# Fetching one gather column in every seventh or eighth slot through SyncE, row by row

## The chip, the cores and the metric

The kernel runs on one core of one Trainium2 chip. The metric is the device time of one execution in microseconds (us). The kernel before takes 8186.28 us, the median of three runs (8181.55 to 8189.47).

## What is computed

The reference is a stack of four graph layers on 6250 nodes with 96 features and 200000 edges sorted by destination: an attention layer, two message layers with a maximum over incoming edges, two with a mean, and three with normalised sums. After each of the four, `x` becomes the layer norm of `x` plus the layer's output. The parts that matter here:

```python
# attention (one layer, 4 heads), loops included
e = leaky_relu(a_src[src] + a_dst[dst], 0.2)
e = exp(e - segment_max(e, dst)[dst])
out = segment_sum(e / denom[dst] * h[src], dst)
# maximum (two layers)
msg = x[src] @ W_msg + edge_attr @ W_edge
agg = segment_max(msg, dst)
# mean and normalised sums (five layers)
agg = segment_sum(h[src], dst)
```

Every one of these takes the row of the source node for each edge, `h[src]`.

## The kernel before

**Layout.** The edges are padded to 200704 and laid out over 128 partitions with T = 1568 consecutive edges each, so that a scan along a partition runs along edges of rising destination. A *column* is the t-th edge of all 128 partitions. Eight columns make a *slot* (S = 8), and a pass over the edges has 196 slots (SLOTS).

**Three gather passes.** Pass 0 is the attention, passes 1 and 2 are the two maximum layers (MAX_PASSES). In each, the node table lies in DRAM (`table0` with 104 columns, `table` with 96), and POOL fetches the source rows of one column with one indirect DMA of 128 rows: `gather_slot` (L452, the DMA is L455), 8 of them per slot. They land in a ring of four slots in SBUF (`CG`, seen as ROWS0 or ROWSW, RING = 4). A place of the ring is free again when ACT has stored the slot's results to `hist0` or `hist` (`hist_stored`, waited for in `gather_pass`). The later five layers need no gather: passes 1 and 2 build, beside their maximum, a matrix of edge counts with which those layers become dense products.

**A slot of the attention pass.** DVE adds the logits of the gathered rows (L1438, after the wait on `gathered`), scans for the running maximum, ACT takes the exponentials and spreads the scales, DVE multiplies and scans (L1459 to L1467), ACT copies the results back to the ring and stores them. SP has nothing to do in this pass.

**A slot of a maximum pass.** Three chains meet:

- The *edge terms*. SP loads the edge features of a slot (L578, tile EA in BUF, two buffers), PE multiplies them with the edge weights (`edge_terms`, L699: four instructions a slot, into psO).
- The *maximum*. DVE adds the gathered rows to the edge terms (L1534) and scans them in two halves (L1541). ACT spreads the resets (L958), copies the results back (L962) and stores them (L967).
- The *counts*. Each slot also holds four counting steps (CS = 4; j = 0 to 3 below). For each, DVE makes four one-hot pieces (L1500, L1503, L1506, L1509), PE multiplies them (L706, L707), and DVE adds the result of two steps earlier to a block in SBUF (`accumulate`, L1514), which SP flushes to `counts16` in DRAM (`flush`, L569, with the four addresses loaded into registers at L566).

The orders that matter are the written ones. PE's program of a slot u is the four edge-term instructions of u, after the wait on `ea_loaded`, and then the four counting steps of u. DVE takes one-hot pieces of step n, and before the third of them (L1506) it waits until step n - 2 has been counted. So in slot u, `accumulate` works at j = 0 and 1 on the last two steps of slot u - 1, and at j = 2 and 3 on the first two steps of u. SP's program of a slot is this:

```python
for u in range(SLOTS):
    if q in MAX_PASSES:
        flush(u)          # address load, then 4 x (wait acc_ready, DMA)
    if q in MAX_PASSES and u + 2 < SLOTS:
        sp.wait_ge(eterm_ready[s], ...)
        sp.dma_start(EA[:, s, :, :], ea[:, 2 * (u + 2):2 * (u + 3), :])
```

The fourth flush of slot u waits for the `accumulate` at j = 1 of slot u + 1, and the load of the edge features of slot u + 2 stands behind it.

Of the kernel before, what the change touches and what calls it, by code (L numbers as in the profile page):

```python
# [82 lines left out]
PIECES_FROM = 4  # L83
SPLIT_BITS, SPLIT_MULT, SPLIT_SHIFT = 5, 2675, 17
assert all(((e >> SPLIT_BITS) * SPLIT_MULT) >> SPLIT_SHIFT == e // T for e in range(EPAD + 1))

# [15 lines left out]
def build(nc, x, src, dst, dst_before, src_tiles, dst_tiles, edge_attr, att_W, att_src, att_dst, gat_bias, proj_WT, proj_b, ln_g, ln_b,  # L102
# [100 lines left out]
    reset_cols = reset_flat.rearrange("p (c k) -> p c k", k=K9)  # L203
    most_all = sb("most_all", [P, 1])
# [114 lines left out]
    same_copied = sem("same_copied")  # L319
    gathered = [sem(f"gathered{r}") for r in range(RING)]  # L320
# [109 lines left out]
    def _(pool):  # L430
# [31 lines left out]
        gather_slot(0, table0, ROWS0)  # L462
# [7 lines left out]
        gather_slot(1, table0, ROWS0)  # L470
# [16 lines left out]
        def gather_pass(q, tab, rows_in):  # L487

            for u in range(2 if q == 0 else 0, SLOTS):
                r, lap = u % RING, q * LAPS + u // RING  # L490
                if u >= RING:
                    pool.wait_ge(hist_stored[r], 16 * lap)
                gather_slot(u, tab, rows_in)
# [28 lines left out]
    def _(sp):  # L522
# [20 lines left out]

        def edge_pass(q):
            if q in MAX_PASSES:
                m = MAX_PASSES.index(q)
                if m == 0:
                    for c in range(2):
                        sp.wait_ge(stage_stored[c], 32)
                    sp.wait_ge(step_row_stored, 16)  # L550
                for s in range(2):
                    if q == MAX_PASSES[1]:
                        sp.wait_ge(eterm_ready[s], ITERS)
                    sp.dma_start(EA[:, s, :, :], ea[:, 2 * s:2 * s + 2, :]).then_inc(ea_loaded[s], 16)
# [92 lines left out]
    def _(pe):  # L647
# [183 lines left out]
        add_sample(0, True)  # L831
        pe.wait_ge(weights_made, 1)
# [48 lines left out]
    def _(act):  # L881
# [24 lines left out]

        def attention_pass():
# [19 lines left out]
            for u in range(SLOTS):  # L927
# [26 lines left out]
        def running_pass(f, q):  # L954
# [16 lines left out]
            for u in range(SLOTS):  # L971
# [122 lines left out]
    def _(dve):  # L1094
# [34 lines left out]
        link(nc.vector.tensor_copy(node_f[:, :], node_i[:, :]))  # L1129
        dve.wait_ge(beyond_added, SAMPLES)  # L1130
        link(ts(run_f[:, :], psA[:, 0:NB], -1.0, 0.0, ALU.add, ALU.max))
        link(nc.vector.tensor_copy(run_i[:, :], run_f[:, :]))
        dve.sem_inc(runs_wanted, 1)

# [295 lines left out]
        def attention_pass():  # L1430

            def logits(u):
# [4 lines left out]
                dve.wait_ge(gathered[r], 16 * S * (u // RING + 1))  # L1437
# [46 lines left out]
        def running_pass(q):  # L1484
# [31 lines left out]
            for u in range(SLOTS):  # L1516
# [16 lines left out]
                dve.wait_ge(gathered[r], 16 * S * (q * LAPS + u // RING + 1))  # L1533
# [330 lines left out]
```

## Time and profile before

| what | value |
|---|---|
| median of three runs | 8186.28 us |
| the profiled execution, its own time | 8188.43 us |
| span of the profiled execution | 8186.6 us |
| granted TensorE clock, mean over the span | 0.64 |
| busy: PE, DVE, ACT, POOL | 52%, 67%, 18%, 59% |
| attention pass (L455 on `table0`) | about 104 to 2160 us |
| first and second maximum pass | about 2337 to 4340 and 4429 to 6430 us |
| count products and the last five layers | 6430 us to the end |

The span runs from the first instruction to the last; the execution's own time has 1.8 us around it. Busy shares are means over stages with different limits, and instructions that issue DMAs on SP or ACT are not counted as busy. Such rows carry a q behind the engine's name (SPq), and their time is that of the issuing instruction, not of the transfer.

### The profile page before, as it was taken

The page shows a single profiled execution, that of the slowest core. Times are in us where ns is not written, and L with a number is a line of the kernel's source. Part 1 is how long each engine was busy: PE and PEld are TensorE (multiplying, and loading weights), DVE is VectorE, ACT ScalarE, POOL GpSimd, SP SyncE. Part 2 cuts the span into 40 slices and gives each one's busy share as a digit, 9 for nine tenths or more (in the row PEclk, how much of TensorE's full clock was granted, in tenths as well). Part 3 has the DMA queues.
Part 4 walks back from the last instruction along what each step waited for, and adds up shares of the span by engine and source line. Part 5 has one row for each costly group of instructions (what it writes and reads, how often), then busy time and mean ns, then how long its engine had stood idle before and what let it go on. Part 6 is the DMA issues. An engine that isn't in the chain of part 4 may idle for free.

```text
span 8186.6 us, 69617 instructions
## 1 busy us (share of the span) xinstructions
PE 4237.1 (52%) x19184; PEld 2464.9 (30%) x19184; DVE 5522.2 (67%) x13233; ACT 1496.0 (18%) x2141; POOL 4868.5 (59%) x5030
## 2 busy tenths in 40 slices
PE   2110000000255556565655555655566498999999
PEld 1000000000221111111113111111111298999999
DVE  4765555555578888888886888888888774222232
ACT  0222222222231111112111111111111200010000
POOL 6777777777647777777776777777777600000000
PEclk6555555555565555556556556565655699999999
DMA  5333333333234444444443444444444275766767
GB/s 132 88 98 85 86 84 87 84 87 85 61 94 130 132 130 130 130 130 130 130 131 101 130 130 130 130 131 131 131 130 130 84 263 199 268 226 228 267 220 247
DMA packets 642159, 1129.62 MB, mean 138 GB/s; under 512 B 164844, under 2 KB 422271, under 8 KB 641618
## 3 DMA queue, kind: packets, MB, share of 16 engines
q1 hardware_dynamic: 360112, 437.17, 16.7%
q0 software_dynamic: 159184, 251.10, 15.4%
q10 hardware_dynamic: 122578, 438.40, 13.4%
q14 instruction: 210, 1.72, 0.1%
q8 instruction: 75, 1.23, 0.1%
HBM read 713.46 MB, written 412.70 MB: 138 GB/s over the span
## 4 chain that ended last, share of the span: by engine, by line
POOL 57%; PE 20%; issue 19%; DVE 3%; ACT 1%; DMA 1%; DVEq 0%; POOLq 0%; ACTq 0%; SPq 0%
POOL CG L455 55%; PE psX L727 6%; PE psB L727 6%; PE psA L727 6%; PE psO L672 1%; POOL EG L512 1%; POOL EG L447 1%; POOL ad_starts L467 1%; ACT X L1006 1%; PE psX L664 0%; PE psO L787 0%; DVE EG L1177 0%; DVE BUF L1126 0%; PE psO L675 0%; DVE halves L1181 0%
## 5 line engine op out<-in xcount | busy, mean ns | idle before, releaser
L455 POOL DMA_INDIRECT CG<-table,BUF x4704 | 4522.0, 961 | 1565.2 <-issue 1432.0
L699 PE MATMUL psO<-WE,BUF 128*128 128x384 f32 x1568 | 1137.5, 881 | 119.6 <-DMA BUF<-in_edge_attr 114.3
L770 PE MATMUL psA<-ident,F 128*100 128x128 f32 x1 | 0.5, 452 | 1699.9 <-DVEq L1412 1699.9
L481 POOL CAST CG<-EG x35 | 26.9, 769 | 1296.6 <-DVEq L1178 1296.6
L958 ACT COPY psX<-BUF 128x384 f32<-128x384 f32 x392 | 189.0, 482 | 3209.0 <-DVE STG L1541 1615.7
L699 PEld LDWEIGHTS psO<-WE,BUF 128*128 128x128 f32 x1568 | 460.7, 324 | 631.8 <-DMA BUF<-in_edge_attr 384.2
L1438 DVE TENSOR_TENSOR terms<-CG,ARENA 128x32 f32<-128x32 f32 x196 | 44.0, 225 | 784.7 <-DMA CG<-table,BUF 784.3
L1503 DVE TENSOR_SCALAR BUF<-iota,EG 128x392 bf16<-128x392 f16 x1568 | 539.1, 344 | 0.0
L706 PE MATMUL psA<-BUF 128*128 128x392 bf16 x523 | 252.5, 483 | 506.7 <-DVE BUF L1509 506.7
L706 PE MATMUL psB<-BUF 128*128 128x392 bf16 x523 | 252.1, 482 | 505.4 <-DVE BUF L1509 505.3
L727 PE MATMUL psB<-CG,BUF 128*128 128x288 bf16 x4018 | 508.7, 287 | 7.6 <-DMA BUF<-counts 7.3
L770 PEld LDWEIGHTS psA<-ident,F 128*100 128x100 f32 x1 | 0.2, 159 | 1700.3 <-DVEq L1412 1700.3
L727 PE MATMUL psA<-CG,BUF 128*128 128x288 bf16 x4018 | 508.6, 287 | 6.7 <-DMA BUF<-counts 6.3
L1500 DVE TENSOR_SCALAR BUF<-iota,EG 128x128 bf16<-128x128 f16 x1568 | 495.5, 316 | 20.8 <-DMA EG<-step_rows 20.8
L706 PE MATMUL psX<-BUF 128*128 128x392 bf16 x522 | 251.4, 482 | 493.3 <-DVE BUF L1509 493.2
L727 PE MATMUL psX<-CG,BUF 128*128 128x288 bf16 x3969 | 501.2, 287 | 0.6 <-POOL CG L484 0.6
L727 PEld LDWEIGHTS psB<-CG,BUF 128*128 128x128 bf16 x4018 | 494.8, 142 | 10.1 <-issue 7.7
L727 PEld LDWEIGHTS psA<-CG,BUF 128*128 128x128 bf16 x4018 | 494.7, 142 | 9.1 <-POOL CG L484 7.4
L1509 DVE TENSOR_SCALAR BUF<-iota,EG 128x392 bf16<-128x392 f16 x1568 | 492.7, 314 | 0.0
L727 PEld LDWEIGHTS psX<-CG,BUF 128*128 128x128 bf16 x3969 | 488.4, 142 | 1.8 <-POOL CG L484 0.8
L1534 DVE TENSOR_TENSOR XTQ<-CG,psO 128x768 f32<-128x768 f32 x196 | 289.0, 1475 | 218.1 <-DMA CG<-table,BUF 218.0
L1534 DVE TENSOR_TENSOR STG<-CG,psO 128x768 f32<-128x768 f32 x196 | 289.0, 1475 | 206.8 <-DMA CG<-table,BUF 206.3
(284 smaller groups left out, 7890.2 us busy)
## 6 DMA issues: line engine op xcount, KB each, us to landing
BUF<-counts SPq DMA_DIRECT2D x245, 784.0 KB, 5.8
BUF<-counts ACTq DMA_DIRECT2D x245, 784.0 KB, 6.4
counts<-BUF SPq DMA_DIRECT2D x1572, 98.0 KB, 2.3
hist<-CG ACTq DMA_DIRECT2D x392, 384.0 KB, 2.6
hist<-CG ACTq DMA_DIRECT2D x196, 416.0 KB, 2.6
CG<-table,BUF POOLq DMA_INDIRECT x4704
BUF<-in_edge_attr SPq DMA_DIRECT2D x392, 128.0 KB
table<-TB SPq DMA_DIRECT2D x14, 336.0 KB, 2.6
```

The source lines that it names most:

```text
L447: pool.indirect_dma_start(out=RUNS[:, g % 2, j, :], out_offset=None, in_=dst_runs, in_offset=bass.IndirectOffsetOnAxis(ap=run_i[:, b:b + 1 ...
L455: pool.indirect_dma_start(out=rows_in[:, u % RING, k, :], out_offset=None, in_=tab, in_offset=bass.IndirectOffsetOnAxis(ap=SRC[:, u * S + ...
L467: pool.indirect_dma_start(out=ad_starts, out_offset=bass.IndirectOffsetOnAxis(ap=start_i[:, b:b + 1], axis=0), in_=ADN[:, b, :], in_offset ...
L512: pool.indirect_dma_start(out=EG[:, b * width:(b + 1) * width], out_offset=None, in_=rec, in_offset=bass.IndirectOffsetOnAxis(ap=last_i[:, ...
L699: mm = pe.matmul(ETERM[:, s, a, 0:4 * DIM], EA[:, s, a, :], WE[:, m, :, :].rearrange("k c d -> k (c d)"), start=True, stop=True)
L706: pe.matmul(sums, LO[:, j, 0, :], RHS[:, j, 0, :], start=True, stop=False)
L727: mm = pe.matmul(sums[:, 0:3 * DIM], CNT16[:, B % 3, b:b + NB * (P - 1) + 1:NB], PARTS[:, b, :], start=b == 0, stop=b == NB - 1, skip_grou ...
L958: nc.scalar.copy(reset_cols[:, :, 1:K9], reset[:, u * S:(u + 1) * S].unsqueeze(1).broadcast_to([P, DIM // 2, S])).then_inc(resets_ready, 1)
L1500: ts(LO[:, j, 0, :], iota16[:, 0:P], STEP[:, 2, n:n + 1], None, ALU.is_equal)
L1503: ts(RHS[:, j, 0, :], iota16[:, :], STEP[:, 0, n:n + 1], None, ALU.is_equal)
L1509: ts(RHS[:, j, 1, :], iota16[:, :], STEP[:, 1, n:n + 1], None, ALU.is_equal).then_inc(onehot_ready, 1)
L1534: tt(max_cols[b][:, :, 1:K9].rearrange("p c (a k) -> p c a k", a=2), ROWSW[:, r, :, :].rearrange("p (a k) c -> p c a k", a=2), ETERM[:, s, ...
```

## The change

In 28 slots of the attention pass (slots 6, 13, ..., 195) and in 24 slots of each maximum pass (7, 15, ..., 191), the eighth column is no longer fetched by POOL. Instead:

- At the start, DVE copies the node numbers of these columns out of the edge list, PE transposes them, and DVE multiplies them by the row size, so that each column's 128 byte offsets stand in one row of `lone_from`.
- SP fetches the 128 rows as 128 DMAs of one row, into one of two buffers `lone_rows`: an address load for every four rows, then four DMAs with register addresses.
- In the attention pass SP does this column after column, each after the column two earlier has been taken.
- In a maximum pass SP does 16 rows in each slot, for slots u = 1 to 188, between `flush(u)` and the load of edge features for slot u + 2; in slot u = 0 it does the first 64 rows of the first such column. Slots 189 to 195 have none.
- ACT copies the finished column from `lone_rows` to its place in the ring (`lone_column`) behind its store of an earlier slot, and DVE waits for `lone_taken` ahead of `gathered` in these slots.

```diff
+LONE_EVERY = (7, 8, 8)
+LONE_SLOTS = [list(range(n - 1, SLOTS, n)) for n in LONE_EVERY]
+LONE = [len(slots) for slots in LONE_SLOTS]
+LONE_SEMS = 8
+LONE_ROWS = P // 8
...
-        def gather_slot(u, tab, rows_in):
+        def gather_slot(q, u, tab, rows_in):
-            for k in range(S):
+            for k in range(S - 1 if u in LONE_SLOTS[q] else S):
...
+        def lone(q, i, first, last):
+            width = 4 * (W0 if q == 0 else DIM)
+            turn_of = sum(LONE[0:q]) + i
+            if first == 0 and i == 0:
+                sp.wait_ge(table_stored, 16 * NG * (q + 1))
+            if first == 0 and turn_of >= 2:
+                sp.wait_ge(lone_taken, turn_of - 1)
+            for p in range(first, last, 4):
+                _, starts_at = nc.values_load_multi_w_load_instructions(lone_from[i:i + 1, min(q, 1), p:p + 4], [mybir.EngineType.SP])
+                for k in range(4):
+                    sp.dma_start(lone_rows[p + k:p + k + 1, turn_of % 2, 0:width // 4].bitcast(U8),
+                                 bass.AP(bytes0 if q == 0 else bytes_w, starts_at[k], [[width, 1], [1, width]])
+                                 ).then_inc(lone_loaded[turn_of % LONE_SEMS], 16)
         def edge_pass(q):
+            if q == 0:
+                sp.wait_ge(lone_listed, 1)
+                for i in range(LONE[0]):
+                    lone(0, i, 0, P)
+                return
...
             for u in range(SLOTS):
                 if q in MAX_PASSES:
                     flush(u)
+                    for i in range(LONE[q]):
+                        due = LONE_SLOTS[q][i] - 10
+                        if u == 0:
+                            lone(q, i, 0, min(P, LONE_ROWS * max(0, -due + 1))) if due < 0 else None
+                        for r in range(8):
+                            if due + r == u and u > 0 or (u == 0 and due + r == 0 and due >= 0):
+                                lone(q, i, r * LONE_ROWS, (r + 1) * LONE_ROWS)
                 if q in MAX_PASSES and u + 2 < SLOTS:
...
+        pe.wait_ge(lone_picked, 1)
+        pe.transpose(psB[0:LONE[0], 0:P], lone_src[:, 0:LONE[0]], ident[:, :])
+        pe.transpose(psB[0:LONE[1], P:2 * P], lone_src[:, LONE[0]:LONE[0] + LONE[1]], ident[:, :]).then_inc(lone_turned, 1)
...
+        def lone_column(q, u):
+            if u not in LONE_SLOTS[q]:
+                return
+            r, turn_of = u % RING, sum(LONE[0:q]) + LONE_SLOTS[q].index(u)
+            act.wait_ge(lone_loaded[turn_of % LONE_SEMS], 16 * P * (turn_of // LONE_SEMS + 1))
+            if u >= RING:
+                act.wait_ge(hist_stored[r], 16 * (q * LAPS + u // RING))
+            rows_in, width = (ROWS0, W0) if q == 0 else (ROWSW, DIM)
+            nc.scalar.copy(rows_in[:, r, S - 1, :], lone_rows[:, turn_of % 2, 0:width]).then_inc(lone_taken, 1)
...
+                lone_column(0, u + 2)
...
+                lone_column(q, u + 1)
...
+        link(nc.vector.tensor_copy(lone_src[:, 0:LONE[0]], SRC[:, first:T:step_t]))
...
+        link(ts(lone_from[0:LONE[0], 0, :], psB[0:LONE[0], 0:P], float(4 * W0), None, ALU.mult))
+        link(ts(lone_from[0:LONE[1], 1, :], psB[0:LONE[1], P:2 * P], float(4 * DIM), None, ALU.mult))
...
+                if u in LONE_SLOTS[q]:
+                    dve.wait_ge(lone_taken, sum(LONE[0:q]) + LONE_SLOTS[q].index(u) + 1)
+                dve.wait_ge(gathered[r], 16 * gathers_until(q, u))
```

SP's program in a maximum pass, before, from the load of edge features for one slot to that for the next (a row is line, operation, destination and source, the shape of the destination, what it waits for, and how many alike follow each other):

```order
L578 DMA BUF<-in_edge_attr 128x256 [waits eterm_ready0]
L566 TENSOR_LOAD EG
L569 DMA counts16<-BUF 128x784 [waits acc_ready] x4
L578 DMA BUF<-in_edge_attr 128x256 [waits eterm_ready1]
L566 TENSOR_LOAD EG
```

The same stretch of the changed kernel, in a slot between 1 and 188 (its first pairs of address load and four rows; there are four such pairs ahead of L626):

```order
L626 DMA BUF<-in_edge_attr 128x256 [waits eterm_ready1]
L607 TENSOR_LOAD EG
L610 DMA counts16<-BUF 128x784 [waits acc_ready] x4
L574 TENSOR_LOAD lone_from
L576 DMA lone_rows<-table 1x384 x4
```

Four address loads and sixteen DMAs of one row now stand between the fourth flush and the load of edge features.

POOL's gathers around slot 6 of the attention pass, before:

```order
L455 DMA CG<-table0,BUF 128x104 [waits hist_stored1]
L455 DMA CG<-table0,BUF 128x104 x7
L455 DMA CG<-table0,BUF 128x104 [waits hist_stored2]
L455 DMA CG<-table0,BUF 128x104 x7
L455 DMA CG<-table0,BUF 128x104 [waits hist_stored3]
```

And now:

```order
L474 DMA CG<-table0,BUF 128x104 [waits hist_stored1]
L474 DMA CG<-table0,BUF 128x104 x7
L474 DMA CG<-table0,BUF 128x104 [waits hist_stored2]
L474 DMA CG<-table0,BUF 128x104 x6
L474 DMA CG<-table0,BUF 128x104 [waits hist_stored3]
```

The slot has seven gathers in place of eight; POOL's other rows and their waits are the same.

## Rows read from the trace of the kernel before

**Rows 1.** The page: the span, busy time by engine, the chain that ended last.

```profile
span 8186.6 us, 69617 instructions
...
PE 4237.1 (52%) x19184; PEld 2464.9 (30%) x19184; DVE 5522.2 (67%) x13233; ACT 1496.0 (18%) x2141; POOL 4868.5 (59%) x5030
...
POOL 57%; PE 20%; issue 19%; DVE 3%; ACT 1%; DMA 1%; DVEq 0%; POOLq 0%; ACTq 0%; SPq 0%
```

**Rows 2.** Groups by line: busy us, mean ns | idle before, releasers.

```profile
L455 POOL DMA_INDIRECT CG<-table,BUF x4704 | 4522.0, 961 | 1565.2 <-issue 1432.0 <-DMA table<-TB 132.6 <-DVEq L1243 0.3
```

**Rows 3.** Timeline (start, duration, engine, line), attention pass, two slots.

```profile
1001.48 0.94 POOL L455 DMA_INDIRECT CG<-table,BUF  x1 [0.30 <-issue]
1002.73 0.94 POOL L455 DMA_INDIRECT CG<-table,BUF  x1 [0.30 <-issue]
...
1009.00 0.21 DVE L1438 TENSOR_TENSOR terms<-CG,ARENA 128x32 f32<-128x32 f32 x1 [4.37 <-DMA CG<-table,BUF]
...
1019.02 0.23 DVE L1438 TENSOR_TENSOR terms<-CG,ARENA 128x32 f32<-128x32 f32 x1 [4.35 <-DMA CG<-table,BUF]
```

**Rows 4.** Timeline, maximum pass, one slot in the middle.

```profile
2999.05 1.48 DVE L1534 TENSOR_TENSOR STG<-CG,psO 128x768 f32<-128x768 f32 x1 [1.10 <-DMA CG<-table,BUF]
...
3005.90 0.46 SPq L578 DMA_DIRECT2D BUF<-in_edge_attr  x1
...
3008.72 2.93 PE L699 MATMUL psO<-WE,BUF 128*128 128x384 f32 x4 [0.23 <-DMA BUF<-in_edge_attr]
3009.30 1.48 DVE L1534 TENSOR_TENSOR XTQ<-CG,psO 128x768 f32<-128x768 f32 x1 [1.17 <-DMA CG<-table,BUF]
```

**Rows 5.** Timeline of DVE, first maximum pass, its first slots.

```profile
2353.68 2.00 DVE L1541 TENSOR_TENSOR_SCAN STG<-psX,STG 128x432 f32<-128x432 f32 x2
...
2357.88 0.61 DVE L1514 SCALAR_TENSOR_TENSOR BUF<-BUF,EG,psA 128x392 bf16<-128x392 bf16 x1
...
2358.80 0.27 DVE L1506 TENSOR_SCALAR BUF<-iota,EG 128x128 bf16<-128x128 f16 x1
...
2359.22 0.61 DVE L1514 SCALAR_TENSOR_TENSOR BUF<-BUF,EG,psB 128x392 bf16<-128x392 bf16 x1
...
2362.57 2.00 DVE L1541 TENSOR_TENSOR_SCAN XTQ<-psX,XTQ 128x432 f32<-128x432 f32 x2
```

**Rows 6.** Timeline of SP, first slots of the first and of the second maximum pass.

```profile
2358.90 0.45 SPq L578 DMA_DIRECT2D BUF<-in_edge_attr  x1
...
4447.61 0.46 SPq L578 DMA_DIRECT2D BUF<-in_edge_attr  x1
```

**Rows 7.** Timeline of PE, first maximum pass: one counting step, the edge terms of slot 2.

```profile
2359.36 0.51 PE L706 MATMUL psA<-BUF 128*128 128x392 bf16 x1 [0.52 <-DVE BUF L1509]
2359.66 0.54 PE L707 MATMUL psA<-BUF 128*128 128x392 bf16 x1
...
2361.52 2.93 PE L699 MATMUL psO<-WE,BUF 128*128 128x384 f32 x4
```

**Rows 8.** SP's instructions by line: duration ns min/median/max, first and last start.

```profile
L566 SPq TENSOR_LOAD <-EG x392: 293/303/696, 2347.6 to 6419.7; - x196
L569 SPq MOVE counts<-BUF x1568: 29/29/29, 2348.2 to 6427.2; - x196
L569 SPq DMA_DIRECT2D counts<-BUF x1568: 332/332/654, 2351.0 to 6427.5; - x196
L578 SPq DMA_DIRECT2D BUF<-in_edge_attr x388: 344/452/596, 2358.9 to 6409.5; - x194
L527 SPq DMA_DIRECT2D WR<-in_L_gnn_b x4: 247/250/258, 28.8 to 29.6; - x4
```

**Rows 9.** Timeline of SP near the start: four loads of one row each, back to back.

```profile
28.77 1.13 SPq L527 DMA_DIRECT2D WR<-in_L_gnn_b  x4
```

**Rows 10.** Timeline of DVE: the last slot's scans in the first and second maximum pass.

```profile
4331.80 2.00 DVE L1541 TENSOR_TENSOR_SCAN XTQ<-psX,XTQ 128x432 f32<-128x432 f32 x2
...
6424.29 2.00 DVE L1541 TENSOR_TENSOR_SCAN XTQ<-psX,XTQ 128x432 f32<-128x432 f32 x2
```

More of the change, by code:

```diff
@@ L83, with gathers_until @@
 PIECES_FROM = 4
+LONE_EVERY = (7, 8, 8)
[3 more added lines that the diff above has]
+LONE_ROWS = P // 8
 SPLIT_BITS, SPLIT_MULT, SPLIT_SHIFT = 5, 2675, 17
 assert all(((e >> SPLIT_BITS) * SPLIT_MULT) >> SPLIT_SHIFT == e // T for e in range(EPAD + 1))
+def gathers_until(q, u):
+    done = [(p, v) for p in range(q + 1) for v in range(u % RING, SLOTS if p < q else u + 1, RING)]
+    return sum(S - (v in LONE_SLOTS[p]) for p, v in done)
 def out_group_base(phase, kind):
@@ L203, in build @@
     reset_cols = reset_flat.rearrange("p (c k) -> p c k", k=K9)
+    lone_rows = sb("lone_rows", [P, 2, W0])
+    lone_from = sb("lone_from", [P, 2, P], I32)
+    lone_src = sb("lone_src", [P, LONE[0] + LONE[1]])
     most_all = sb("most_all", [P, 1])
@@ L319, in build @@
     same_copied = sem("same_copied")
+    lone_picked = sem("lone_picked")
+    lone_turned = sem("lone_turned")
+    lone_listed = sem("lone_listed")
+    lone_loaded = [sem(f"lone_loaded{r}") for r in range(LONE_SEMS)]
+    lone_taken = sem("lone_taken")
     gathered = [sem(f"gathered{r}") for r in range(RING)]
@@ L461, in _ @@
         pool.wait_ge(table_stored, 16 * NG)
-        gather_slot(0, table0, ROWS0)
+        gather_slot(0, 0, table0, ROWS0)
         pool.wait_ge(node_idx, 1)
@@ L469, in _ @@
                                     bounds_check=EPAD - 1, oob_is_err=False).then_inc(ad_scattered, 16)
-        gather_slot(1, table0, ROWS0)
+        gather_slot(0, 1, table0, ROWS0)
         pool.wait_ge(ad_stored, 16)
@@ L492, in gather_pass @@
                     pool.wait_ge(hist_stored[r], 16 * lap)
-                gather_slot(u, tab, rows_in)
+                gather_slot(q, u, tab, rows_in)
         for q in range(GATHER_PASSES):
@@ L542, in store_table @@
                 sp.dma_start(tab[:, bass.ds(g * GB, GB), :], tv[:, bass.ds(g * GB, GB), :]).then_inc(table_stored, 16)
-        def edge_pass(q):
+        bytes0, bytes_w = table0.bitcast(U8).tensor, table.bitcast(U8).tensor
+        def lone(q, i, first, last):
[11 more added lines that the diff above has]
+                                 ).then_inc(lone_loaded[turn_of % LONE_SEMS], 16)
+        def edge_pass(q):
+            if q == 0:
[3 more added lines that the diff above has]
+                return
             if q in MAX_PASSES:
@@ L1129, in _ @@
         link(nc.vector.tensor_copy(node_f[:, :], node_i[:, :]))
+        first, step_t = S * LONE_SLOTS[0][0] + S - 1, S * LONE_EVERY[0]
+        link(nc.vector.tensor_copy(lone_src[:, 0:LONE[0]], SRC[:, first:T:step_t]))
+        first, step_t = S * LONE_SLOTS[1][0] + S - 1, S * LONE_EVERY[1]
+        link(nc.vector.tensor_copy(lone_src[:, LONE[0]:LONE[0] + LONE[1]], SRC[:, first:T:step_t]))
+        dve.sem_inc(lone_picked, 1)
         dve.wait_ge(beyond_added, SAMPLES)
@@ L1133, in _ @@
         dve.sem_inc(runs_wanted, 1)
+        dve.wait_ge(lone_turned, 1)
+        link(ts(lone_from[0:LONE[0], 0, :], psB[0:LONE[0], 0:P], float(4 * W0), None, ALU.mult))
+        link(ts(lone_from[0:LONE[1], 1, :], psB[0:LONE[1], P:2 * P], float(4 * DIM), None, ALU.mult))
+        dve.sem_inc(lone_listed, 1)
         link(nc.vector.memset(H[:, :, :], 0.0))
@@ L1436, in logits @@
                 z = terms[:, 1, :, 1:K9]
-                dve.wait_ge(gathered[r], 16 * S * (u // RING + 1))
+                if u in LONE_SLOTS[0]:
+                    dve.wait_ge(lone_taken, LONE_SLOTS[0].index(u) + 1)
+                dve.wait_ge(gathered[r], 16 * gathers_until(0, u))
                 link(tt(z.rearrange("p h k -> p k h"), ROWS0[:, r, :, SW:W0], AD[:, here, :], ALU.add))
@@ L1532, in running_pass @@
                         step(nc.vector.tensor_copy(max_cols[b][:, :, 0:1], max_cols[1 - b][:, :, S:K9]))
-                dve.wait_ge(gathered[r], 16 * S * (q * LAPS + u // RING + 1))
+                if u in LONE_SLOTS[q]:
+                    dve.wait_ge(lone_taken, sum(LONE[0:q]) + LONE_SLOTS[q].index(u) + 1)
+                dve.wait_ge(gathered[r], 16 * gathers_until(q, u))
                 tt(max_cols[b][:, :, 1:K9].rearrange("p c (a k) -> p c a k", a=2),
```

## The prediction

> **What bounds the kernel now.** I read the page first, for what the end hangs on: POOL holds 57% of the chain that ended last, "issue" another 19%, while DVE is the busiest engine with 67% [rows 1]. The groups by line then say what POOL does there: 4704 gathers of one column, 961 ns each, and 1432 us of "issue" between them [rows 2]. Together that is (4522 + 1432) / 4704 = 1.27 us for a gather. POOL waits for nothing else, so it issues gathers without a break, and a gather less is worth 1.25 to 1.27 us wherever POOL sets the pace. Whether it does is read from two timelines.
>
> In the attention pass the slots follow each other at 10.02 us (1009.00 to 1019.02), DVE stands 4.4 us of each waiting for gathered rows, and gathers follow each other at 1.25 us: eight of them are a slot [rows 3]. POOL sets the pace with room to spare.
>
> In the maximum pass a slot takes 10.25 us here, and DVE waits only 1.1 to 1.2 us for rows [rows 4]. POOL sets the pace there too, with little behind it. What DVE can do alone is seen at the start of a pass, where the gathers are ahead and no wait stands on its rows: 8.89 us between the scans of two slots (2353.68 to 2362.57) [rows 5].
>
> **The chain behind POOL.** In a maximum pass the load of edge features for slot u + 2 stands in SP's program behind the fourth flush of slot u, which DVE releases at j = 1 of slot u + 1. PE takes those features ahead of its counting steps of slot u + 2, and DVE at j = 2 of slot u + 2 can't go on before the first of these is counted. So there is a ring of waits, one turn of which advances two slots. Its pieces:
>
> - DVE from its third accumulate of a slot (j = 2) to the end of the second accumulate of the next (j = 1): 8.89 - (2359.22 - 2358.49) = 8.16 us [rows 5]; 2358.49 is 2357.88 + 0.61.
> - SP's fourth flush, from there to the load of edge features: 2358.90 - 2358.49 = 0.41 us [rows 5, 6].
> - From the issue of that load to PE's first edge-term matmul: 3008.72 - 3005.90 = 2.82 us, where PE waited for it [rows 4].
> - Four edge-term matmuls: 2.93 us [rows 4, 7].
> - One counting step: 2359.36 to 2360.20, 0.84 us [rows 7].
> - DVE's last two one-hot pieces to its accumulate: 2359.22 - 2358.80 = 0.42 us [rows 5].
>
> The sum is 15.58 us for two slots, against some 20.3 us that POOL takes for 16 gathers. So 4.7 us of slack are left, and they are SP's to spend between flush and load.
>
> **What the change takes away.** 28 gathers in the attention pass and 24 in each maximum pass.
>
> - Attention: 28 x 1.25 = 35 us, if SP keeps up. SP is empty there and must do a column in the time of 55 gathers, 55 x 1.25 = 68.8 us. With the prices below a column is 32 x 1.74 = 55.7 us, so it does. ACT's copy and DVE's extra wait lie in DVE's 4.4 us. I take -35 us.
> - Maximum passes: 48 x 1.27 = 61 us, but only while POOL still sets the pace.
>
> **What it adds to SP in a maximum pass.** 16 rows a slot: four address loads and 16 DMAs, all between the fourth flush and the load of edge features. An address load of four registers is 0.30 us [rows 8]; with the gap behind it I take 0.34. A DMA of one row exists at the start of the kernel, with a fixed address: 0.25 us each [rows 8], four in 1.13 us, so (1.13 - 0.25) / 3 = 0.29 us from one to the next [rows 9]. The new ones have register addresses, so each also has a MOVE of 0.03 us [rows 8] and a gap behind that, which I estimate at another 0.03. That is 0.35 us a row, 0.34 + 4 x 0.35 = 1.74 us for four rows, and L = 7.0 us for 16.
>
> From below: the MOVE costs nothing, 0.30 + 4 x 0.29 a batch, L = 5.8. From above: a row costs what the flush of 128 rows costs, 0.33 us [rows 8], with 0.10 for gaps and MOVE, 0.34 + 4 x 0.43, L = 8.2. I take the middle value because the one-row load is the nearest row in shape. The farthest row is the load of edge features itself, 0.45 us [rows 8]; it is a rival below.
>
> The Trainium skill's page "DMA: Bandwidth & Descriptors" (Latency and other measured facts) gives a floor of about 600 ns for a register load from memory, and says that the compiler unrolls it by four to amortise it. The trace shows 293 ns at the least for such a load of four registers, half of that, and the measurement decides; by the page's figure L would be 8.2 us, and the sum below about 8845 us.
>
> **The sum in the maximum passes.** The ring becomes 15.58 + 7.0 = 22.58 us for two slots, 11.29 us a slot, above the 10.0 us that POOL then needs. POOL's saving there is worth nothing, and the slack is gone. In slot 0, SP does 64 rows, 28 us, ahead of the load for slot 2. For the first pass:
>
> - that load moves from 2358.90 [rows 6] to 2386.9;
> - slot 2's third accumulate comes 2.82 + 2.93 + 0.84 + 0.42 = 7.01 us later, at 2393.9;
> - slot 190's comes 188 slots later, at 2393.9 + 188 x 11.29 = 4516.4;
> - the last five slots run at DVE's own 8.89 us, and from accumulate to scan are 3.35 us (2359.22 to 2362.57) [rows 5]: the last scan begins at 4564.2, in place of 4331.8 [rows 10]. That is +232 us.
>
> The second pass, from 4447.61 [rows 6] to 6424.29 [rows 10], comes to +229 us in the same way.
>
> The rest: four small DVE operations and two transposes at the start. A small DVE operation is 0.21 us [rows 3], so about 1 us, of which I count all. ACT's copies (52 in the first two passes, 24 in the third) lie in its waits. The flushes stay whole: SP needs 2.5 us a slot for its own work and 7.0 for the new, under 11.29.
>
> Sum: -35 + 232 + 229 + 1 = +427 us on the profiled execution's own 8188.4 us, so **8615 us**. That execution lies 2 us above the median of the runs, which I leave out.
>
> **The range.** With L = 5.8 and the edge load landing in 2.62 us, as in the first slots (2358.90 to 2361.52) [rows 6, 7], the ring is 21.2 us, 0.68 us a slot less than forecast: 188 x 0.68 + 5 = 133 us a pass, and the time 8350. With L = 8.2 the ring is 23.8 us, 0.6 us a slot more: 122 us a pass, and the time 8860.
>
> **The rivals.**
>
> - *Hidden, and faster: 8093 us.* If the four address loads and 16 DMAs fit into the ring's slack, POOL keeps the pace and the whole saving counts: -35 - 61 + 1 = -95 us. It decides at 2 x 10.0 - 15.58 = 4.4 us for L, or 0.19 us a row. For it: SP waits most of each slot for DVE, so in total it has the time. Against it: where the new work stands, and no DMA in SP's rows takes under 0.24 us. Chance 0.08.
> - *Partly hidden: 8150 to 8350.* The ring has more slack than I find, say because PE's edge terms or the edge load are quicker once the other transfers are spread out; every us off the ring is worth 0.5 us a slot, 94 us a pass. Chance 0.07.
> - *Register DMAs as dear as the edge load: about 9590 us.* A row then costs 0.45 + 0.10 us, L = 4 x (0.34 + 2.2) = 10.2 us, and the ring 12.9 us a slot: 310 us a pass more than forecast, 9235. SP would also be late in the attention pass, 32 x 2.54 = 81.3 us a column against 68.8, which adds 28 x 12.5 = 350 us. Against it: that load carries 128 rows, and the one-row load took half as long. Chance 0.05, and 0.04 for anything else above 8870.
> - *Forecast: the ring through the edge load sets the pace.* Chance 0.76.
>
> A measurement of this kernel can tell about 0.2% (16 us) from no change. Faster by more than that is the first rival and a little of the second, 0.09; within it 0.02; slower 0.89. The range 8350 to 8880 holds the forecast's 0.76 and, at its edges, a little of the neighbours.
>
> **What would show it.** Right: in the maximum passes slots of about 11.3 us; 16 rows on SP in about 7.0 us between flush and edge load; PE waiting for the edge load some 5 us a slot where it waited about 1; DVE waiting for PE's counts at L1506's place, not for gathers; POOL waiting for `hist` stores where it waited for nothing; and attention slots of 9.85 us on average. Wrong, if DVE still waits for gathers in the maximum passes (then the new work fits, and the time falls), if SP takes under 4.4 us for 16 rows, or if in the attention pass ACT waits for rows from SP at each column (then a row costs more than 0.45 us).

## The result and the profile after

The change takes 8713.12 us (median of eight runs, 8710.59 to 8717.24) against 8187.17 us before: 1.0642 times the time, 95% interval 1.0631 to 1.0654. The forecast was 8615 us in 8350 to 8880. The direction and the ring of waits came as forecast. One term of the ring, the address loads, was too small, and others were too large, which hid part of it.

The page after, first the span, the busy time and the chain that ended last, then three of its groups (busy us, mean ns | idle before, releaser):

```profile
span 8711.8 us, 91666 instructions
...
PE 3942.7 (45%) x19186; PEld 2582.2 (30%) x19186; DVE 5529.3 (63%) x13237; ACT 1515.3 (17%) x2217; POOL 4760.7 (55%) x4954
...
PE 26%; DVE 22%; POOL 18%; SPq 17%; issue 10%; DMA 5%; ACT 1%; DVEq 0%; POOLq 0%; ACTq 0%
...
L474 POOL DMA_INDIRECT CG<-table,BUF x4628 | 4416.6, 954 | 2177.8 <-issue 1297.7
L747 PE MATMUL psO<-WE,BUF 128*128 128x384 f32 x1568 | 1142.3, 883 | 2148.2 <-DMA BUF<-in_edge_attr 2148.2
L1581 DVE TENSOR_SCALAR BUF<-iota,EG 128x128 bf16<-128x128 f16 x1568 | 411.0, 262 | 983.5 <-PE psX L755 338.3
```

POOL held 57% of the chain before [rows 1] and holds 18% now, and no engine has taken its place: PE, DVE and SP share it, as a ring of waits does. POOL has 76 gathers less and 613 us more idle time in front of the others [rows 2]. PE waits 2148 us for edge features, DVE 983 us in front of its third one-hot piece. The waits by pair (us in total, times, longest) add POOL's new one:

```profile
PE psO L747 <- DMA BUF<-in_edge_attr: 2148.2, 387, 31.3
POOL CG L474 <- issue: 1297.7, 4255, 0.3
POOL CG L474 <- DMA hist<-CG: 745.1, 368, 6.9
DVE BUF L1581 <- PE psX L755: 338.3, 126, 27.9
```

PE waits 2148.2 / 387 = 5.55 us a slot. POOL waits for the stores that empty the ring of gathered rows: it is ahead and is held back.

One turn of the ring in the first maximum pass, from the chain of waits (start, duration, what):

```profile
3195.79 2.18 DMA BUF<-in_edge_attr
3198.01 2.93 PE psO L747 x4
3200.94 0.33 PE psA L754
3201.27 0.34 PE psA L755
3201.63 0.25 DVE BUF L1581
...
3203.97 1.38 DVE XTQ L1611
3205.37 2.00 DVE XTQ L1618 x2
...
3209.65 0.54 DVE BUF L1589
3210.21 0.33 SPq L610
3210.58 1.01 SPq L574
3211.68 0.30 SPq L576
...
3217.46 0.56 SPq L574
3218.11 0.26 SPq L576
...
3219.39 2.17 DMA BUF<-in_edge_attr
```

Read downwards: the edge load lands, PE's terms, a count, DVE through two slots' work, the fourth flush (L610), sixteen rows with their four address loads (L574, L576), the next edge load. The turn advances two slots and takes 3219.39 - 3195.79 = 23.60 us. Against the forecast, in its order:

| piece | forecast | this turn |
|---|---|---|
| DVE, third one-hot piece to fourth flush | 8.16 + 0.42 | 3210.21 - 3201.63 = 8.58 |
| flush to first address load | 0.41 | 0.37 |
| edge load, issue to first matmul | 2.82 | 3198.01 - 3195.79 = 2.22 |
| edge terms | 2.93 | 2.93 |
| one counting step | 0.84 | 3201.63 - 3200.94 = 0.69 |
| SP's sixteen rows, L | 7.0 | 3219.39 - 3210.58 = 8.81 |
| sum | 22.58 | 23.60 |

This turn is a long one. From first address load to edge load, the mean over 376 slots is 8.15 us. The scans show the mean turn: DVE's first scans of slots 19 and 179.

```profile
2561.35 2.00 DVE L1618 TENSOR_TENSOR_SCAN XTQ<-psX,XTQ 128x432 f32<-128x432 f32 x2
...
4410.76 2.00 DVE L1618 TENSOR_TENSOR_SCAN XTQ<-psX,XTQ 128x432 f32<-128x432 f32 x2
...
4582.91 2.00 DVE L1618 TENSOR_TENSOR_SCAN XTQ<-psX,XTQ 128x432 f32<-128x432 f32 x2
...
6957.16 2.00 DVE L1618 TENSOR_TENSOR_SCAN XTQ<-psX,XTQ 128x432 f32<-128x432 f32 x2
```

(4410.76 - 2561.35) / 160 = 11.56 us a slot, 23.12 a turn, where 11.29 was forecast. So without L the ring is 23.12 - 8.15 = 14.97 us.

SP's prices stand in its instructions by line (duration min/median/max in ns, first and last start):

```profile
L574 SPq TENSOR_LOAD <-lone_from x2432: 314/563/1391, 183.5 to 6901.1; - x188
L576 SPq MOVE lone_rows<-table x9728: 29/29/37, 184.0 to 6902.7; - x199
L576 SPq DMA_DIRECT2D lone_rows<-table x9728: 221/228/1026, 184.1 to 6902.7; - x199
```

A row was priced well: 0.23 us, and from one to the next 0.32 at the median and 0.35 in the mean, as forecast. The address load was not: 0.56 us in place of 0.30. The first load of a slot, which stands behind the four flushes, took more still, 0.75 us (median of 370). In the mean the four loads of a slot took 2.5 us where the forecast has 4 x 0.30 = 1.2; that makes up the difference between 8.15 and 7.0.

Where the time went, between the two profiled executions. Attention: the last gather of the pass starts at 2112.1 where it was 2144.9, -33 us. First maximum pass: the last scan 4582.91 against 4331.80, +251 and so +284 for the pass with its earlier start. Second: 6957.16 against 6424.29 [rows 10], so +282 more. The sum is +533. The rest of the kernel took 8 us less, behind the last scan (1754.6 against 1762.3 us to the end); why stays open.

### The profile page after: what moved, and what is told of

It is laid out like the page before. It is cut to its first block, busy times and chain, and to the rows that moved or that the text cites. A ratio compares the mean times of both kernels' runs of the same rounds, so it can differ in the third digit from the quotient of the medians.

```text
span 8711.8 us, 91666 instructions
## 1 busy us (share of the span) xinstructions
PE 3942.7 (45%) x19186; PEld 2582.2 (30%) x19186; DVE 5529.3 (63%) x13237; ACT 1515.3 (17%) x2217; POOL 4760.7 (55%) x4954
## 4 chain that ended last, share of the span: by engine, by line
PE 26%; DVE 22%; POOL 18%; SPq 17%; issue 10%; DMA 5%; ACT 1%; DVEq 0%; POOLq 0%; ACTq 0%
POOL CG L474 17%; SPq L576 10%; PE psO L747 6%; SPq L574 6%; PE psX L775 6%; PE psB L775 5%; PE psA L775 5%; DVE BUF L1589 5%; DMA BUF<-in_edge_attr 5%; DVE XTQ L1618 3%; DVE BUF L1584 2%; DVE XTQ L1611 2%; DVE BUF L1581 2%; DVE STG L1618 2%; DVE BUF L1578 2%
## 5 line engine op out<-in xcount | busy, mean ns | idle before, releaser
L474 POOL DMA_INDIRECT CG<-table,BUF x4628 | 4416.6, 954 | 2177.8 <-issue 1297.7
L747 PE MATMUL psO<-WE,BUF 128*128 128x384 f32 x1568 | 1142.3, 883 | 2148.2 <-DMA BUF<-in_edge_attr 2148.2
L1581 DVE TENSOR_SCALAR BUF<-iota,EG 128x128 bf16<-128x128 f16 x1568 | 411.0, 262 | 983.5 <-PE psX L755 338.3
L1575 DVE TENSOR_SCALAR BUF<-iota,EG 128x128 bf16<-128x128 f16 x1568 | 426.2, 272 | 18.7 <-DMA EG<-step_rows 18.7
L1618 DVE TENSOR_TENSOR_SCAN XTQ<-psX,XTQ 128x432 f32<-128x432 f32 x392 | 392.8, 1043 | 6.7
L1618 DVE TENSOR_TENSOR_SCAN STG<-psX,STG 128x432 f32<-128x432 f32 x392 | 392.7, 1043 | 6.7
L1589 DVE SCALAR_TENSOR_TENSOR BUF<-BUF,EG,psA 128x392 bf16<-128x392 bf16 x523 | 320.0, 612 | 0.0
L1589 DVE SCALAR_TENSOR_TENSOR BUF<-BUF,EG,psB 128x392 bf16<-128x392 bf16 x523 | 319.9, 612 | 0.0
```

The source lines that it names most:

```text
L474: pool.indirect_dma_start(out=rows_in[:, u % RING, k, :], out_offset=None, in_=tab, in_offset=bass.IndirectOffsetOnAxis(ap=SRC[:, u * S + ...
L747: mm = pe.matmul(ETERM[:, s, a, 0:4 * DIM], EA[:, s, a, :], WE[:, m, :, :].rearrange("k c d -> k (c d)"), start=True, stop=True)
L1575: ts(LO[:, j, 0, :], iota16[:, 0:P], STEP[:, 2, n:n + 1], None, ALU.is_equal)
L1581: ts(LO[:, j, 1, :], iota16[:, 0:P], STEP[:, 3, n:n + 1], None, ALU.is_equal)
L1589: stt(ACC[:, j, :], ACC[:, (j - 1) % CS, :], STEP[:, 4, n:n + 1], step_sums[k % 3], ALU.mult, ALU.add).then_inc(acc_ready, 1)
L1618: scan = nc.vector.tensor_tensor_scan(out=columns, data0=reset_flat, data1=columns, initial=0.0, op0=ALU.add, op1=ALU.max)
```

## The experiments

All ratios are to the kernel before, timed beside it. Each diff is against the change. By *slot* I mean the mean distance of scans from slot 20 to slot 180 in the maximum passes. Two rivals to the ring are tested beside it: SP simply has too much to do (A), or the transfers crowd each other (B).

**1. The edge load ahead of the rows.** The same work in another order.

```diff
                 if q in MAX_PASSES:
                     flush(u)
+                if q in MAX_PASSES and u + 2 < SLOTS:
+                    sp.wait_ge(eterm_ready[s], ...)
+                    sp.dma_start(EA[:, s, :, :], ...)
                     for i in range(LONE[q]):
...
-                if q in MAX_PASSES and u + 2 < SLOTS:
-                    sp.wait_ge(eterm_ready[s], ...)
-                    sp.dma_start(EA[:, s, :, :], ...)
```

> The load of edge features stands ahead of the single rows in SP's program of a maximum pass; every transfer is the same. Ring theory (the edge load behind the rows paces two slots): the ring loses the rows, what is left is SP's own work of about 10.7 us a slot (0.4 edge load, 0.5 address load, 1.9 flushes, 7.8 rows), so slots of 10.7 us in place of 11.56 and about 8390 us. Rival A (SP is simply full, wherever the rows stand): 8713. Rival B (the one-row transfers disturb the other transfers): 8713.

8544.24 us, 1.0434 (1.0416 to 1.0451), slots 11.14 and 11.12. Between the two expectations. PE's wait for edge features is gone, yet the slots hardly shrank. The timeline of SP says why:

```profile
3201.18 7.07 SPq L576 DMA_DIRECT2D lone_rows<-table  x16
3208.94 2.06 SPq L610 DMA_DIRECT2D counts<-BUF  x4
3211.04 0.47 SPq L619 DMA_DIRECT2D BUF<-in_edge_attr  x1
3212.29 7.31 SPq L576 DMA_DIRECT2D lone_rows<-table  x16
```

Rows, flushes, edge load and the address loads in the gaps follow each other without a wait: a slot is 3212.29 - 3201.18 = 11.11 us of SP's own work. The prediction had 2.5 + 7.0 = 9.5. So order matters, but right behind the ring stands rival A; both limits lie within half a microsecond, and the price of the address load is in each. Measured against the 10.17 us of a slot before, SP's total alone accounts for about 0.96 of the 1.39 us that the change lost a slot; the ring adds the rest. What DVE waits for is now the landing of the late flushes:

```profile
DVE BUF L1590 <- DMA counts<-BUF: 795.0, 377, 25.2
```

**2. The attention pass alone.**

```diff
-LONE_SLOTS = [list(range(n - 1, SLOTS, n)) for n in LONE_EVERY]
+LONE_SLOTS = [list(range(n - 1, SLOTS, n)) for n in LONE_EVERY[0:1]] + [[], []]
...
```

The copy, the transpose and the product that list the columns of the maximum passes go too.

> The single rows are kept in the attention pass alone; the maximum passes are as in the kernel before. Ring theory: POOL's 28 gathers are saved and nothing else changes, 8187 - 33 = 8154 us, slots of the attention pass at 9.85 us. Rival B (one-row transfers slow the gathers): 8187 or above.

8155.59 us, 0.9959 (0.9945 to 0.9973). As expected: 32 us less, and the loss is all in the maximum passes.

**3. Half the rows a slot.** Every sixteenth slot of the maximum passes, eight rows a slot.

```diff
-LONE_EVERY = (7, 8, 8)
+LONE_EVERY = (7, 16, 16)
...
-LONE_ROWS = P // 8
+LONE_ROWS = P // 16
...
-                        due = LONE_SLOTS[q][i] - 10
+                        due = LONE_SLOTS[q][i] - 18
...
-                        for r in range(8):
+                        for r in range(16):
```

> In the maximum passes every 16th slot instead of every 8th, 8 rows a slot instead of 16. Ring theory: the rows take 4.2 us, the ring 15.0 + 4.2 = 19.2 us for two slots, under POOL's 20.2, so POOL paces again: 8187 - 33 - 24 x 1.27 = 8124 us, up to 8145 with what is left of the 32 rows in slot 0. Rival A: the same, SP has room. Rival B: half of the loss, about 8430 us.

8076.51 us, 0.9864 (0.9847 to 0.988). The threshold holds: L is 4.12 us (mean of 376 slots, as for the change), the ring 14.97 + 4.12 = 19.1 us, under POOL's two slots, and the saving comes back. But it is some 50 us more than expected, mostly because the gathers came closer together; experiments 9 to 12 go after that.

**4. The same transfers from fixed addresses.** In the maximum passes, rows 0 to 127 of the table instead of those of the edges: no address loads and no MOVEs. These columns hold other rows than the reference needs.

```diff
-                _, starts_at = nc.values_load_multi_w_load_instructions(...)
+                if q == 0:
+                    _, starts_at = nc.values_load_multi_w_load_instructions(...)
+                else:
+                    starts_at = [width * (p + k) for k in range(4)]
```

> In the two maximum passes the single rows come from fixed addresses (rows 0 to 127 of the table, so these columns hold other rows than the edges ask for): as many transfers of the same size, but no address loads and no register moves on SP. Ring theory: 16 rows take 16 x 0.27 = 4.3 us, the ring 19.3 us for two slots, under POOL's 20.0: 8187 - 33 - 61 = 8093 us, up to 8125 with the 64 rows of slot 0. Rival A: the same. Rival B (the transfers themselves): 8713.

8095.97 us, 0.9889 (0.9873 to 0.9906), slots 9.98. All 6144 transfers of the maximum passes are there and the loss is not. They read 128 neighbouring rows, though, in place of scattered ones; experiment 8, with the very transfers of the change and no loss, closes that gap. Rival B falls; what costs is SP's time for addresses, where it stands. L is 4.90 us here, and the ring 14.97 + 4.90 = 19.87, or 9.94 a slot: just under POOL's pace.

**5. One address load for sixteen rows.**

```diff
-            for p in range(first, last, 4):
+            for p in range(first, last, 16):
...
-                for k in range(4):
+                for k in range(16):
```

> One address load for sixteen rows in place of four loads for four each, everything else as in the change. In the trace of the change the load takes 0.56 us (median) where it follows row transfers, and a row 0.32 us. Theory F (a load's cost is nearly fixed, whatever the number of addresses): the sixteen rows hold SP 0.6 + 16 x 0.32 = 5.7 us in place of the 7.9 and 8.8 us seen, so the turn of two slots falls from 23.1 to 20.5 to 20.8 us, a slot from 11.56 to 10.25 to 10.4, and the time from 8713 to between 8190 and 8315 us. Theory R (the cost grows with the registers, 0.14 us each): one load of about 2.2 us, the time stays within 25 us of 8713.

8474.42 us, 1.0348 (1.0331 to 1.0365): between the theories, as the load's price is. The load of sixteen:

```profile
L575 SPq TENSOR_LOAD <-lone_from x608: 1108/1465/3242, 184.1 to 6659.9; - x152
```

1.47 us where four loads of 0.56 took 2.25. L fell from 8.15 to 7.02 us; half of that, 0.57 us a slot, is what the ring gives, and the slots fell by 0.62 to 10.94.

**6. Four address loads first, then sixteen rows.** Same instructions as in the change, in another order.

```diff
-            for p in range(first, last, 4):
-                _, starts_at = nc.values_load_multi_w_load_instructions(...)
-                for k in range(4):
+            for p in range(first, last, 16):
...
+                starts_at = []
+                for h in range(p, p + 16, 4):
+                    starts_at += nc.values_load_multi_w_load_instructions(lone_from[i:i + 1, at, h:h + 4], ...)[1]
+                for k in range(16):
```

> The same four address loads of four rows, but all four ahead of the sixteen row transfers and not between them. Theory P (a load is long because it stands behind row transfers that were just issued): the first load may stay at 0.56 us, the other three fall to the 0.30 us that loads took in the kernel before, the sixteen rows hold SP about 0.6 + 3 x 0.3 + 16 x 0.32 = 6.6 us, a slot falls from 11.56 to about 10.7 us and the time to 8340 to 8420 us. Theory K (a load of four costs 0.56 us wherever it stands when it is used this often): the time stays at 8713 within 25 us and the median load at 0.56.

8530.07 us, 1.0415 (1.0398 to 1.0433), slots 11.10.

```profile
L577 SPq TENSOR_LOAD <-lone_from x2432: 292/305/1422, 183.8 to 6715.6; - x188
```

The median load is back at 0.30 us. So a load's price depends on what SP issued just before it: long behind row transfers, short behind another load. The one of before that the forecast took stood behind a single edge load, which SP had issued after waiting for DVE. The nearest neighbour is not all of it: in the change the flush's own address load, behind an edge load as before, took 0.49 us at the median where it took 0.30 [rows 8], now that rows stand ahead of that edge load:

```profile
L607 SPq TENSOR_LOAD <-EG x392: 296/490/617, 2313.9 to 6953.5; - x196
```

What the load waits for in these places no run shows. L is 7.28 us, not the 6.6 expected, in part because the first of the four, behind the flushes, takes 0.70 us (median of 370). A turn fell by 2 x 0.46 = 0.92 us, L by 0.87.

**7. No rows in slot 0.** The first column by rows is that of slot 15.

```diff
-LONE_SLOTS = [list(range(n - 1, SLOTS, n)) for n in LONE_EVERY]
+LONE_SLOTS = [list(range(n - 1 if n == 7 else 2 * n - 1, SLOTS, n)) for n in LONE_EVERY]
```

> The first column by row transfers in a maximum pass is that of slot 15, not slot 7, so the 64 rows that SP issued in slot 0 of each pass are spread over slots 5 to 12 like all others. If those 28 us are on the path, as the prediction has them, the second pass's share and the first's both go: 8713 - 2 x 27 + 2 x 1.25 for the one gather that comes back, about 8660 us (8650 to 8672). Rival: the start is hidden under the end of the pass before, or is made up later, and the time stays within 15 us of 8713.

8646.47 us, 1.0558 (1.0541 to 1.0576): 67 us less, 33 a pass. In the change the scan of slot 2 came 36.8 us after that of slot 1 and here 10.1, which is 27; the rest I had left out: slots 1 to 4 have no rows at all here and run at 10 us.

**8. Edges first and one load for sixteen rows.** Edits 1 and 5 together.

> The edge load ahead of the rows in SP's program, as in the kernel with the edges first (8544 us, slots 11.13), and one address load for sixteen rows. If what held that kernel was SP's own program of a slot (rows, then the address and the stores of the counts that stand behind the rows), the 2.2 to 2.6 us that three loads less give bring SP under the pace of POOL's gathers: slots of 9.96 to 10.17, and 8080 to 8140 us, faster than the kernel before. Rival: the loads' cost grows with the registers, then 8544 within 25 us stays.

8105.51 us, 0.9901 (0.9884 to 0.9917), slots 10.0, as expected. Cutting SP's own work of a slot below POOL's pace, in an order in which nothing waits behind the rows, turns a loss of 6% into a gain of 1% with the same transfers. The load of sixteen took 1.26 us here.

Set beside experiment 5 this is the sharpest test of the ring against rival A: the two kernels hold the same instructions and differ only in where the edge load stands. In experiment 5 SP still waits 1.2 us of each slot (mean from 2600 to 4200 us), so its own work, some 9.75 us, is less than POOL's 10.0; yet a slot takes 10.94 us there and 10.00 here. A full SP can't make that difference; the place of the edge load does.

**9. The same, and no rows in slot 0.** Edits 1, 5 and 7.

> Edges first, one address load for sixteen rows, and the first column by rows that of slot 15 (no 64 rows in slot 0). With the first two of these alone the time was 8105.5 us, and its third slot began 28 to 29 us after the second where 9.5 to 10 us is usual. If those two starts are on the path: 8105.5 - 2 x 18.5 + 2 x 1.25 = about 8071 us (8062 to 8082). Rival: they are made up later, and 8100 to 8110 us stays.

8081.33 us, 0.9864 (0.9847 to 0.988), at the upper edge of what was expected.

**10. Half the rows, edges first, one load for eight rows, none in slot 0.** Edits 1, 3 and 7, and the load as in 5 with eight in place of sixteen.

> Every sixteenth slot of the maximum passes (eight rows a slot), the edge load ahead of the rows, one address load for eight rows, and no rows collected in slot 0. The kernel with half the rows alone took 8076.5 us at slots of 9.956 us, its gathers 1.257 us apart, and its third slot began some 12 us late. Theory N (POOL's gathers set the pace, and their length has nothing to do with the order of SP's commands): 8076.5 - 2 x 12 + 2 x 1.25 = about 8055 us. Rival T (the gathers were short there because the late edge loads had shifted DVE's one-hot work against them; with the edge load on time they go back to 1.269 us apart, as they did with edges first and sixteen rows to a load): slots of 7.94 x 1.269 = 10.07 us, 45 us more, about 8100 us.

8122.0 us, 0.9917 (0.9901 to 0.9934). It does less on SP than kernel 3, has the edge loads on time, and is slower by 45 us. Rival T was right in kind: the gathers went back to their old distance. The 24 us that both theories gave to the late start did not come.

**11. Every thirty-second slot.** Four rows a slot, behind them the edge load as in the change.

```diff
-LONE_EVERY = (7, 8, 8)
+LONE_EVERY = (7, 32, 32)
...
-LONE_ROWS = P // 8
+LONE_ROWS = P // 32
...
-                        due = LONE_SLOTS[q][i] - 10
+                        due = LONE_SLOTS[q][i] - 34
...
-                        for r in range(8):
+                        for r in range(32):
```

> Every thirty-second slot of the maximum passes: four rows a slot, one address load, the edge load behind them as in the change. SP is far from full and PE should hardly wait longer than before. Theory C (only the count of the gathers matters): 8187.5 - 32 in attention - 2 x 6 x 1.27 in the maximum passes + 1 = about 8141 us, gathers 1.270 us apart. Rival T (a small delay of the edge loads already shifts DVE's work against the gathers, which then come 1.257 us apart): 2 x 1562 x 0.0135 = 42 us less, about 8099 us.

8095.8 us, 0.9884 (0.9868 to 0.9901): rival T again, on the number. Six gathers less a pass can't be worth the 60 us that lie between this kernel and the one with the attention pass alone.

**12. Half the rows behind, none in slot 0.** Edits 3 and 7.

> As the kernel with half the rows, whose edge loads stand behind the rows (8076.5 us, gathers 1.257 us apart), but the first column by rows is that of slot 31, so no rows are collected in slot 0. It differs from the kernel of every sixteenth slot with the edge load first (8122 us, gathers 1.270 us apart) in the order of SP's commands and in its address loads of four rows. If the order of the commands is what makes the gathers short: 1.257 us apart again, and 8076.5 - 2 x 12 + 2 x 1.25 = about 8055 us (8048 to 8066). Rival: the short gathers came from the late start of each pass, which shifted the two engines against each other once; then 1.270 us apart and about 8100 to 8122 us.

8083.25 us, 0.9865 (0.9848 to 0.9881). The gathers stayed short (1.259 us apart), so one shift at the start of a pass is not what decides. Experiments 10 and 12 differ in the place of the edge load and in the size of the address loads (eight or four), but all kernels that POOL paces sort by the place alone: behind the rows 1.257 to 1.259 us (3, 11, 12), ahead of them 1.269 to 1.270 (8, 9, 10), whatever the loads. Experiment 4, behind too, has 1.265, of which about 0.01 are POOL's waits for stores. That the late start is worth 12 us a pass was wrong: in kernel 3 POOL gathered from 2301.7 to 4256.0 us and here from 2309.7 to 4269.0, no less. So a late scan at the start is made up here. In experiment 9 the same edit was worth 24 us; in kernel 8, which it was made to, SP waits only 0.1 us of a slot (mean from 2600 to 4200 us) against 3.1 in kernel 3, so it has hardly any room to catch up. That this is the reason was not tested.

The gathers of the first maximum pass in four of these kernels: before, experiments 3, 10 and 11, one row each from the view of the gather's line (count, duration min/median/max in ns, first and last start).

```profile
L455 POOL DMA_INDIRECT CG<-table,BUF x1568: 940/945/1168, 2337.3 to 4327.5; - x196
```

```profile
L474 POOL DMA_INDIRECT CG<-table,BUF x1556: 940/944/1102, 2301.7 to 4256.0; - x195
```

```profile
L474 POOL DMA_INDIRECT CG<-table,BUF x1557: 940/945/1098, 2305.1 to 4281.7; - x195
```

```profile
L474 POOL DMA_INDIRECT CG<-table,BUF x1562: 940/944/1229, 2305.7 to 4268.7; - x196
```

First to last start over one less than the count: 1.270, 1.257, 1.270 and 1.258 us. The median is the same in all; what differs is how many are long: of the gathers of this pass, 24% take 1 us or more before, 23% in experiment 10, and 6% and 5% in experiments 3 and 11. The groups of PE's edge terms in experiments 10 and 11 show which kernels are which:

```profile
L749 PE MATMUL psO<-WE,BUF 128*128 128x384 f32 x1568 | 1133.7, 878 | 118.6 <-DMA BUF<-in_edge_attr 111.4
```

```profile
L747 PE MATMUL psO<-WE,BUF 128*128 128x384 f32 x1568 | 1143.3, 884 | 646.5 <-DMA BUF<-in_edge_attr 646.3
```

With PE waiting 111 us for edge features (114 before) the gathers are 1.270 us apart; with 646 us, or 1438 in experiment 3, they are 1.257 to 1.258. Three kernels are level at the fastest time, 0.9864 to 0.9865 of the kernel before (experiments 3, 9 and 12).

## Why the prediction was right, and where not

**What bounds the kernel before.** Right. POOL set the pace in all three gather passes: the attention pass alone gave 32 us, and in the maximum passes the saving appears as soon as SP is out of the way (experiments 3, 4, 8, 9).

**Attention, -35 us.** -33. Slots of 9.86 us on average, where 9.85 was said. One wait was not foreseen, at the first column, where ACT stood 12 us for its rows; POOL went on gathering beside it without a gap:

```profile
247.90 0.28 ACT L967 COPY CG<-lone_rows 128x104 f32<-128x104 f32 x1 [11.97 <-DMA lone_rows<-table]
```

The "wrong" sign named for attention, ACT waiting at each column, did not show: ACT waited for rows twice in the whole kernel, 16.8 us in all.

**The ring sets the pace.** Right, and tested by its threshold: L may be 4.4 us, said the prediction; with the measured 14.97 it is 2 x 10.0 - 14.97 = 5.0. With 4.12 and 4.90 POOL paced, with 7.02, 7.28 and 8.15 the ring did, at 10.94, 11.10 and 11.56 us a slot. The 14.97 comes from the change alone; with it the ring gives (14.97 + 7.02) / 2 = 11.00 and 11.13 us for experiments 5 and 6, so it holds there to 0.06 us. Experiments 5 and 8 set it apart from a full SP. That POOL's saving counts for nothing then was right too. What the prediction did not see is how close the next limit stood: see SP's own work below.

**L = 7.0 us, the step that failed.** It was 8.15. The address load was put at 0.30 us from the flush's load [rows 8]; it took 0.56 behind rows and 0.75 behind flushes, while the rows came out at the 0.35 us forecast. That row was the right instruction in the wrong surroundings: experiment 6 shows 0.30 us behind another load. The range did reach L = 8.2, but by dearer rows, which did not come; that 8.15 lies inside it is luck. The prediction had weighed a dearer load once: by the Trainium skill's page "DMA: Bandwidth & Descriptors" (Latency and other measured facts), with its floor of about 600 ns for such a load, it estimated L = 8.2 and about 8845 us, and set that aside for the measured 0.30. The trace of the change comes near the page's figure, with a median of 563 ns; yet as a floor it doesn't hold, as 305 ns in experiment 6 shows.

**The rest of the ring, 15.58 us.** Too long as well, at 14.97: in the turn shown the edge load landed in some 2.2 us where 2.82 was taken, and the counting step came to 0.69 in place of 0.84. By luck this hides about half of the miss: +1.15 - 0.61 = 0.54 us a turn, 0.27 a slot, 188 x 0.27 = 51 us a pass. That is about the distance from +232 and +229 to +284 and +282.

**64 rows in slot 0, 28 us.** Near: 31 us, by the same address loads. SP's rows of that slot and the edge load that followed, in the timeline of the change:

```profile
2325.92 30.69 SPq L576 DMA_DIRECT2D lone_rows<-table  x64
2356.66 0.37 SPq L626 DMA_DIRECT2D BUF<-in_edge_attr  x1
```

Experiment 7 gives 33 us a pass back without them, of which 27 are the late scan of slot 2.

**SP's own work, 9.5 us a slot.** Too low, by the same address loads: 11.1 us in experiment 1. It cost the forecast nothing, as the ring was longer, but it spoiled the expectation of experiment 1. The edge load behind the rows sets the pace of the change, yet moving it alone gains only 0.43 us a slot: the prediction had POOL's 10.0 us as the limit behind the ring, and SP's 11.1 stood between them. In the change SP waits only 0.6 us of a slot (mean from 2600 to 4200 us).

## What to carry to other kernels

Work given to an idle queue costs by what stands behind it in that queue's program: SP waited for 7.5 of the 10.2 us of each slot before the change, and still 8 us in front of one load cost 1.4 us a slot: that load closed a ring with some 5 us of slack, and SP's own work had grown to 11.0 us, past POOL's pace. Add up the ring, then test it by halving the new work and by moving it behind the critical command; expect the queue's total to be the next limit. Take an instruction's price from a row with the same neighbours: the address load was 0.30 to 0.75 us by what had been issued before it.

## What the runs showed of the hardware

**Address loads.** Right behind row transfers, a load of four addresses took 0.56 us at the median, of eight 0.80 (experiment 10), of sixteen 1.26 (experiments 5 and 8): not fixed and not in proportion, so fewer, larger loads gain. Right behind the four flushes, four took 0.75 (the change) and sixteen 1.58 (experiment 5). Behind another load, four took 0.30 (experiment 6).

**Gathers that fall in step with DVE.** A likely reason why late edge loads shorten the gathers is seen in two stretches of the timeline, POOL's gathers and DVE's accumulates during the one-hot work. Before:

```profile
3006.07 1.02 POOL L455 DMA_INDIRECT CG<-table,BUF  x1 [0.30 <-issue]
3006.19 0.61 DVE L1514 SCALAR_TENSOR_TENSOR BUF<-BUF,EG,psX 128x392 bf16<-128x392 bf16 x1
...
3007.39 1.02 POOL L455 DMA_INDIRECT CG<-table,BUF  x1 [0.30 <-issue]
3007.51 0.61 DVE L1514 SCALAR_TENSOR_TENSOR BUF<-BUF,EG,psA 128x392 bf16<-128x392 bf16 x1
```

In experiment 3:

```profile
3007.45 0.95 POOL L474 DMA_INDIRECT CG<-table,BUF  x1 [0.30 <-issue]
...
3008.11 0.63 DVE L1589 SCALAR_TENSOR_TENSOR BUF<-BUF,EG,psA 128x392 bf16<-128x392 bf16 x1
...
3008.71 0.94 POOL L474 DMA_INDIRECT CG<-table,BUF  x1 [0.30 <-issue]
...
3009.66 0.60 DVE L1589 SCALAR_TENSOR_TENSOR BUF<-BUF,EG,psB 128x392 bf16<-128x392 bf16 x1
```

Before, the gather takes 1.02 us, with its gap the same 1.32 us as DVE's step, so the two stay in step and gather after gather meets the same piece of DVE's work 0.12 us after its start. In experiment 3 the two drift and the gathers take 0.94 or 0.95. That the place of the edge load in SP's program decides which of the two happens more often is shown (experiments 3 and 8 to 12). That the long gathers come from falling in step with DVE is read from these stretches alone and not tested; it fits that in the attention pass, where DVE makes no one-hot pieces, only 1% of the gathers take 1 us or more. What in DVE's work would lengthen a gather stays open. The Trainium skill's page "SBUF — State Buffer" (SBUF: two separate sides) says that GpSimd can't write the descriptors of its own DMAs while some fast forms of DVE's instructions hold a port that the two share. No run here tests whether the 0.08 us come from that.
